# A split-fp16 3x3 convolution: from pairs of rows to fours of rows, with the masks ahead of the sparse step

## The chip, the cores and the metric

The kernel runs on one core of a Trainium2 chip. The metric is the device time in microseconds (us), here of the one core that runs. The engines are named as in the profile: PE (TensorE matmul), PEld (its weight load), DVE (VectorE), ACT (ScalarE), POOL (GpSimd), SP (SyncE). SPq and POOLq are the instructions by which SP and POOL issue DMAs.

## The reference

x is 16 images of 128 channels, 112 x 112, fp32; the weight is 128 x 128 x 3 x 3. Each image is normalized over 32 groups of 4 channels (mean and variance over 4 x 112 x 112). Of each four neighbouring channels of a pixel only the two of largest magnitude are kept, of the weights likewise. Then comes a 3 x 3 convolution with padding 1, the bias and the residual:

```python
def nm_sparsify_last(t, m=4, n=2):
    b = t.reshape(-1, m)
    a = jnp.abs(b)
    topv, _ = jax.lax.top_k(a, n)
    keep = (a >= topv[:, n - 1:n]) & (a != 0.0)
    return jnp.where(keep, b, 0.0).reshape(t.shape)

xs = sparsify_input(_gn(x))       # over the channels
ws = sparsify_weight(weight)      # over the input channels
out = x + conv(xs, ws, padding=1) + bias_p[None, :, None, None]
```

## The kernel before

An image is cut into 7 chunks of 16 rows (1792 pixels). A chunk t passes through these steps, each on one engine and in the order in which that engine's program is written; semaphores carry the dependencies.

- Statistics. ACT adds up the channel sums of a chunk in two passes (add_up, L429), 12 chunks ahead. Once an image DVE (finish_tuples, channel_stats, keep_means, keep_var, keep_scale) and PE (mean_products, var_product) make means and scales.
- The mask. The four channels of a block must lie in one partition, so the chunk is loaded a second time in another layout: SP issues four DMAs of 224 KB into xb (L261), one for each quarter of the pixels. There is one buffer xb. ACT takes the absolute value of x minus the mean in place (absolute, L385). DVE's compare (L567, L568, L570, L572) finds the pairwise minima and maxima, threshold (L578, L583) the second largest and from it mask_b. SP writes mask_b to DRAM (L266) and reads it back in the layout of channels as mask_c (L274). This is move_mask; between the two DMAs it issues the loads of the next chunk, since mask_b's chunk no longer needs xb.
- The sparse values. DVE's sparse (L592) makes z, ACT's high (L393) the fp16 high part in x16[:, 0], DVE's low (L598) the rest in x16[:, 1].
- The product. Both operands are split in a high and a low fp16 part. DVE's combine (L607 to L610) makes four sums and differences of rows for pairs of output rows. PE runs 88 products of up to 448 columns a chunk: for each half chunk (q = 0, 1) and each parity of rows nine high-high taps (main, L744), corrections with six products each, and two injections (L798, L800) of partial sums that ACT has read out of PSUM as m16 (keep_m1, L402; keep_both, L408).
- The end. ACT's evacuate (L418) scales the sums, adds the bias and writes half a chunk to stage. DVE's residual (L615) adds stage to xs. POOL then issues the store of the chunk (L361) and, when it has landed, the reload of the same place with the image after the next (L365).

Each engine walks over slots, one a chunk. In slot t DVE runs compare(t + 4), sparse(t + 3), threshold(t + 4), low(t + 3), combine(t + 2), residual(t); ACT runs absolute(t + 4) between the keeps and evacuate(t, 0), then more keeps, high(t + 3), add_up and evacuate(t, 1). Ahead of the first slot a prologue of about 90 us prepares weights, statistics and the first chunks; there the weights are sparsified on DVE, split on POOL, and turned on PE in 27 blocks.

## Time and profile before

| | |
|---|---|
| median of 3 runs | 2027.51 us (2025.94 to 2027.9) |
| profiled execution, span | 2017.2 us |
| busy: PE, DVE, ACT | 1894.1 us (94%), 1833.6 us (91%), 1207.9 us (60%) |
| POOL busy | 136.2 us (7%) |
| DMA | 362.39 MB, 180 GB/s in the mean |

The span runs from the first to the last instruction that the profiler recorded; the measured time holds some 10 us around it. "Busy" is the union of the times in which an engine had an instruction in work. An instruction's start to the start of the next one on the same engine is often a little less than its duration, as they overlap by some 0.1 us. In a row of a timeline the bracket at the end is the time the engine sat idle ahead of the instruction, and what ended it. The granted clock of PE is 1.00 at full speed (2.4 GHz), 0.5 at 1.2 GHz.

### The profile page before, as it was taken

To read this page: it belongs to the slowest core of one execution; us is meant where nothing else is said; L and a number is where in the kernel's file an instruction comes from. 1 tells how busy PE (TensorE), PEld (TensorE's weight loads), DVE (VectorE), ACT (ScalarE), POOL (GpSimd) and SP (SyncE) were. 2 spreads that over 40 slices of the span, in tenths; PEclk is the share of its full clock that TensorE was granted. 3 is DMA by queue.
4 is the path that set the end of the run, shared out by engine and by line. 5 is a ranking of instruction groups with operands and counts; after the bars stand their busy time and mean duration, and the time that the engine had idled before them with its cause. 6 is when DMAs were issued, how large, how long until landed. Compare 5 with 4: busy or idle time off the path is not lost.

```text
span 2017.2 us, 27523 instructions
## 1 busy us (share of the span) xinstructions
PE 1894.1 (94%) x9979; PEld 971.5 (48%) x9979; DVE 1833.6 (91%) x1772; ACT 1207.9 (60%) x1348; POOL 136.2 (7%) x247
## 2 busy tenths in 40 slices
PE   0599999999999999999999999999999999999998
PEld 0244544555445545444545454445544555455554
DVE  7999998999999999999999999899999999999992
ACT  4656666666666656656666665666656666664442
POOL 4000000000000000000000000000000000000000
PEclk9799999999999999999999999999999999999999
DMA  8466666666566666666665665656666566654431
GB/s 255 144 182 186 190 192 177 190 192 187 183 186 184 190 182 187 185 181 192 191 191 182 187 191 180 191 178 192 180 185 193 185 192 185 188 177 129 139 114 73
DMA packets 173030, 362.39 MB, mean 180 GB/s; under 512 B 72032, under 2 KB 144096, under 8 KB 172896
## 3 DMA queue, kind: packets, MB, share of 16 engines
q1 hardware_dynamic: 140640, 155.00, 31.8%
q0 software_dynamic: 32256, 205.54, 27.4%
q8 instruction: 92, 1.51, 0.3%
q14 instruction: 42, 0.34, 0.1%
HBM read 232.03 MB, written 128.45 MB: 179 GB/s over the span
## 4 chain that ended last, share of the span: by engine, by line
DVE 38%; DMA 21%; issue 17%; SPq 11%; ACT 8%; PE 4%; DVEq 0%; POOL 0%; POOLq 0%; ACTq 0%
DMA xb<-x 21%; DVE mask_b L583 11%; SPq L261 10%; ACT xb L385 8%; DVE tmp L567 6%; DVE tmp L568 5%; DVE tmp L578 3%; PE banks L744 3%; DVE tmp L572 3%; DVE x L598 2%; SPq L266 1%; DVE tmp L570 1%; DVE v L608 1%; DVE v L609 1%; DVE v L610 1%
## 5 line engine op out<-in xcount | busy, mean ns | idle before, releaser
L744 PE MATMUL banks<-x,w_hi 128*128 128x444 f16 (+3 forms) x4032 | 835.1, 352 | 0.0
L744 PE MATMUL banks<-v,w_sum 128*128 128x444 f16 (+1 forms) x2688 | 583.3, 353 | 21.7 <-DVE v L610 19.3
L744 PEld LDWEIGHTS banks<-x,w_hi 128*128 128x128 f16 x4032 | 395.7, 98 | 368.2 <-issue 3.7
L385 ACT ACTIVATE xb<-xb,params 128x1792 f32<-128x1792 f32 x110 | 196.8, 1789 | 510.7 <-DMA xb<-x 505.3
L744 PEld LDWEIGHTS banks<-v,w_sum 128*128 128x128 f16 x2688 | 263.0, 99 | 264.3 <-issue 25.4
L429 ACT ACTIVATE junk<-xs,shift 128x1792 f16<-128x1792 f32 x214 | 379.7, 1774 | 7.2 <-DMA xs<-x 6.6
L744 PE MATMUL banks<-v,w_lo 128*128 128x444 f16 (+1 forms) x1344 | 328.5, 353 | 44.5 <-ACT m L408 43.1
L393 ACT ACTIVATE x<-z,params 128x1792 f16<-128x1792 f32 x112 | 200.4, 1790 | 215.8 <-DVE z L592 215.8
L744 PE MATMUL banks<-v,w_hi 128*128 128x444 f16 (+1 forms) x1344 | 328.3, 353 | 0.0
L418 ACT ACTIVATE stage<-banks,bias_s,w_pow 128x896 f32<-128x896 f32 x224 | 241.8, 1080 | 34.6 <-PE banks L800 27.5
L615 DVE TENSOR_TENSOR xs<-xs,stage 128x1792 f32<-128x1792 f32 x112 | 226.1, 2019 | 23.4 <-ACT stage L418 23.4
L598 DVE SCALAR_TENSOR_TENSOR x<-z,params,x 128x1792 f16<-128x1792 f32 x112 | 232.7, 2078 | 1.9 <-ACT x L393 1.9
L592 DVE SCALAR_TENSOR_TENSOR z<-xs,params,mask_c 128x1792 f32<-128x1792 f32 x112 | 232.9, 2079 | 0.3 <-DMA mask_c<-mask_dram 0.3
L583 DVE TENSOR_TENSOR mask_b<-xb,tmp 128x1792 uint8<-128x1792 f32 x110 | 223.9, 2036 | 3.8
L567 DVE TENSOR_TENSOR tmp<-xb 128x896 f32<-128x896 f32 x110 | 120.0, 1091 | 109.6 <-ACT xb L385 109.4
L744 PEld LDWEIGHTS banks<-v,w_lo 128*128 128x128 f16 x1344 | 124.4, 98 | 187.1 <-ACT m L408 81.4
L744 PEld LDWEIGHTS banks<-v,w_hi 128*128 128x128 f16 x1344 | 131.6, 98 | 123.0
L361 POOL DMA_DIRECT2D out<-xs x112 | 60.2, 537 | 1431.0 <-DVE xs L615 1419.4
L607 DVE TENSOR_TENSOR v<-x 128x1792 f16<-128x1792 f16 x112 | 122.3, 1092 | 22.1 <-PE banks L800 10.3
L402 ACT ACTIVATE m<-banks 128x448 f16<-128x448 f32 x224 | 120.1, 536 | 13.9 <-PE banks L744 13.6
L610 DVE TENSOR_TENSOR v<-x 128x1792 f16<-128x1792 f16 x112 | 121.5, 1085 | 0.0
L608 DVE TENSOR_TENSOR v<-x 128x1792 f16<-128x1792 f16 x112 | 121.5, 1085 | 0.0
(84 smaller groups left out, 1027.5 us busy)
## 6 DMA issues: line engine op xcount, KB each, us to landing
xs<-x POOLq DMA_DIRECT2D x112, 896.0 KB, 4.8
out<-xs POOLq DMA_DIRECT2D x112, 896.0 KB, 3.8
xb<-x SPq DMA_DIRECT2D x440, 224.0 KB, 4.0
mask_dram<-mask_b SPq DMA_DIRECT2D x112, 224.0 KB, 2.1
mask_c<-mask_dram SPq DMA_DIRECT2D x112, 224.0 KB, 4.2
stage<-x SPq DMA_DIRECT2D x4, 224.0 KB, 7.3
xs<-x SPq DMA_DIRECT2D x4, 224.0 KB, 7.8
v<-weight SPq DMA_DIRECT2D x1, 576.0 KB, 3.6
```

What stands on the lines that cost most here:

```text
L261: sp.dma_start(dst[GROUPS * q:GROUPS * (q + 1), :, :], x_block[b, :, :, px]).then_inc(done, 16)
L385: nc.scalar.activation(blk, blk, ACT.Abs, bias=params[:, p, 1:2], scale=1.0).then_inc(abs_done, 1)
L393: nc.scalar.activation(rows(0, k), z[:, :], ACT.Copy, scale=params[:, p, 2:3]).then_inc(hi_done, 1)
L418: nc.scalar.activation(dst, src, ACT.Identity, bias=bias_s[:, 0:1], scale=w_pow[:, 3:4]).then_inc(set_free, 1)
L429: nc.scalar.activation(junk[:, :], xs[:, p, pix(k)], ACT.Square if square else ACT.Identity, bias=shift[:, 0:1], scale=1.0, accum_out=sums ...
L567: V.tensor_tensor(tmp[:, 0:2, :], blk[:, 0:2, :], blk[:, 2:4, :], ALU.min).then_inc(pair_min, 1)
L583: V.tensor_tensor(mask_b[:, :, :], blk, tmp[:, 1:2, :].to_broadcast([P, BLOCK, QPIX]), ALU.is_ge).then_inc(mask_done, 1)
L592: V.scalar_tensor_tensor(out=z[:, :], in0=xs[:, p, pix(k)], scalar=params[:, p, 0:1], in1=mask_c[:, :], op0=ALU.subtract, op1=ALU.mult).th ...
L598: V.scalar_tensor_tensor(out=rows(1, k), in0=z[:, :], scalar=params[:, p, 2:3], in1=rows(0, k), op0=ALU.mult, op1=ALU.subtract).then_inc(l ...
L608: V.tensor_tensor(v16[:, ring, 1], d1, d2, ALU.add)
L615: V.tensor_tensor(xs[:, p, pix(k)], xs[:, p, pix(k)], stage[:, :, :].rearrange("p h w -> p (h w)"), ALU.add).then_inc(stage_free, 1)
L744: return nc.tensor.matmul(dst[:, :, u:v], w, src[:, :, u + dx:v + dx], start=start, stop=stop, skip_group_check=True)
```

## The change

Products. Output rows are taken in fours (FOURS = 4 fours a chunk, one PSUM bank for each row of the four, 448 columns). Five row products with combined filters (W0, WB, W1, WC, W2 and the low parts L0 to LUE, all in w_all) replace the pairs. The product of the middle filter with the sum of two neighbouring rows (shared_product) is made once and copied by ACT to the bank of the second row that needs it (seed, PSUM to PSUM). The corrections of high and low parts go through differences of rows (diff_product), and a product made ahead of the others (pre_products, one slot early) is kept by ACT (keep_pre), subtracted on DVE (pre_diff) and injected (add_pre). A chunk takes 80 products. Each chunk uses one unit of four banks; there are two units.

DVE. combine is replaced by pair_sums (fp32 sums of neighbouring rows of z, 896 elements), sum_low (their low part; the high part is ACT's sum_high), near_diffs (ef, 1792 fp16 elements, and f1, 896), far_diffs (g3, 896) and pre_diff (448).

Order. In slot t DVE now runs compare(t + 3) and threshold(t + 3), then sparse(t + 2), pair_sums, near_diffs(t + 1), low(t + 2), sum_low, far_diffs(t + 1), pre_diff(t + 1), residual(t). SP writes a mask as soon as it is made, waits for the sparse step of the chunk before, and then issues the loads of the next chunk. ACT runs two seeds, both add_ups, high(t + 2), sum_high, keep_pre(t + 1), absolute(t + 4), evacuate(t, 0), evacuate(t, 1). The mask's place in DRAM is doubled. In the prologue the weights move from the place of v16 to parts of x16, the weight sums take nine steps on POOL, and 39 blocks are turned.

The diff, cut to the functions named here:

```diff
-            def move_mask(c, following):
+            def move_mask(c, odd, following):
                 sp.wait_ge(mask_done, c + 1)
-                sp.dma_start(mask_out, mask_b[:, :, :].rearrange("p j n -> p (j n)")).then_inc(mask_out_done, 16)
+                sp.dma_start(mask_out[odd], mask_b[:, :, :].rearrange("p j n -> p (j n)")).then_inc(mask_out_done, 16)
+                if not isinstance(c, int) or c > 0:
+                    sp.wait_ge(z_done, c)
                 if following is not None:
                     load_block(*following, xb[:, :, :], xb_loaded)
                 sp.wait_ge(mask_out_done, 16 * (c + 1))
-                if isinstance(c, int) and c == 1:
-                    sp.wait_ge(z_done, 1)
-                sp.dma_start(mask_c[:, :].rearrange("p (q n) -> p q n", q=QUARTERS), mask_in).then_inc(mask_moved, 16)
+                sp.dma_start(mask_c[:, :].rearrange("p (q n) -> p q n", q=QUARTERS),
+                             mask_in[odd]).then_inc(mask_moved, 16)
...
+                if exists(t + 3):
+                    fi, fp, fk = ahead(i, p, s, 4)
+                    move_mask(t + 3, 1 - unit_of(p, s), (2 * fi + fp, fk) if exists(t + 4) else None)
...
+            def sum_high(c, i, p, k):
+                act.wait_ge(sum_done, c + 1)
+                nc.scalar.activation(s16[:, unit_of(p, k), 0], s_view, ACT.Copy,
+                                     scale=params[:, p, 2:3]).then_inc(sum_hi_done, 1)
...
+            def keep_pre(t, p, s):
+                act.wait_ge(pre_done, t + 1)
+                nc.scalar.activation(kept16[:, :, :], banks[:, unit_of(p, s), 1:3, 0:YPIX], ACT.Copy,
+                                     scale=MSCALE).then_inc(pre_kept, 1)
+            def seed(t, p, s, n):
+                act.wait_ge(shared_done, 2 * t + n + 1)
+                nc.scalar.activation(banks[:, unit_of(p, s), 3 * n, 0:YPIX], banks[:, unit_of(p, s), 1 + n, 0:YPIX],
+                                     ACT.Copy).then_inc(seeded, 1)
...
+            def evacuate(t, p, s, n):
+                act.wait_ge(half_done, 2 * t + n + 1)
+                if n == 0:
                     act.wait_ge(stage_free, t + 1)
-                dst = stage[:, q * QROWS:(q + 1) * QROWS, :].rearrange("p (r e) w -> p e r w", e=2)
-                src = banks[:, bank_set(p, s, q), :, 0:TPIX].rearrange("p e (r w) -> p e r w", w=W)
+                dst = stage[:, :, :].rearrange("p (g e) w -> p e g w", e=4)[:, 2 * n:2 * n + 2]
+                src = banks[:, unit_of(p, s), 2 * n:2 * n + 2, 0:YPIX].rearrange("p e (g w) -> p e g w", w=W)
                 nc.scalar.activation(dst, src, ACT.Identity, bias=bias_s[:, 0:1],
-                                     scale=w_pow[:, 3:4]).then_inc(set_free, 1)
+                                     scale=w_pow[:, 3:4]).then_inc(half_free, 1)
...
-                fi, fp, fk = ahead(i, p, s, 12)
+                fi, fp, fk = ahead(i, p, s, 11)
                 before = sums_before(2 * fi + fp, fk)
-                keep_both(t, p, s, 0)
-                keep_m1(t, p, s, 1)
-                if s == 3 and exists(t + CHUNKS):
+                seed(t, p, s, 0)
+                seed(t, p, s, 1)
+                if exists(t + 11):
+                    add_up(fi, fp, fk, False, before)
+                    add_up(fi, fp, fk, True, before + 1)
+                if s == 4 and exists(t + CHUNKS):
                     square_root(b + 1)
+                if exists(t + 2):
+                    high(t + 2, *ahead(i, p, s, 2))
+                    sum_high(t + 2, *ahead(i, p, s, 2))
+                if exists(t + 1):
+                    ni, nq, nk = ahead(i, p, s, 1)
+                    keep_pre(t + 1, nq, nk)
                 if exists(t + 4):
                     absolute(t + 4, *ahead(i, p, s, 4))
-                if exists(t + 12):
-                    add_up(fi, fp, fk, False, before)
                 evacuate(t, p, s, 0)
-                keep_both(t, p, s, 1)
-                if exists(t + 1):
-                    ni, nq, nk = ahead(i, p, s, 1)
-                    keep_m1(t + 1, nq, nk, 0)
-                if exists(t + 3):
-                    high(t + 3, *ahead(i, p, s, 3))
-                if exists(t + 12):
-                    add_up(fi, fp, fk, True, before + 1)
                 evacuate(t, p, s, 1)
...
             def compare(c, blk=xb[:, :, :]):
                 dve.wait_ge(abs_done, c + 1)
-                if isinstance(c, int) and 1 <= c < 4:
+                if not isinstance(c, int) or c > 0:
                     dve.wait_ge(mask_done, c)
+                if not isinstance(c, int) or c > 1:
+                    dve.wait_ge(sum_lo_done, c - 1)
...
+            def pair_sums(c):
+                dve.wait_ge(z_done, c + 1)
+                zp = z[:, :].rearrange("p (g j e w) -> p e j g w", j=2, e=2, w=W)
+                V.tensor_tensor(s_view, zp[:, 0], zp[:, 1], ALU.add).then_inc(sum_done, 1)
...
+            def sum_low(c, i, p, k):
+                dve.wait_ge(sum_hi_done, c + 1)
+                V.scalar_tensor_tensor(out=s16[:, unit_of(p, k), 1], in0=s_view, scalar=params[:, p, 2:3],
+                                       in1=s16[:, unit_of(p, k), 0], op0=ALU.mult,
+                                       op1=ALU.subtract).then_inc(sum_lo_done, 1)
...
+            def near_diffs(c, k):
+                dve.wait_ge(lo_done, c + 1)
+                four = x16[:, :, 1 + k * CROWS:1 + (k + 1) * CROWS, :].rearrange("p a (g h j) w -> p a h g (j w)",
+                                                                                 h=2, j=2)
+                V.tensor_tensor(ef[:, :, :, :], four[:, :, 1], four[:, :, 0], ALU.subtract)
+                V.tensor_tensor(f1[:, :, :, :], xrow(slice(0, 2), k, -1), xrow(slice(0, 2), k, 1), ALU.subtract)
+            def far_diffs(c, k, lows):
                 dve.wait_ge(lo_done, lows)
-                ring = (p * CHUNKS + k) % 2
-                d0, d1, d2, d3 = (x16[:, :, k * CROWS + n:k * CROWS + n + CROWS - 1:2, :] for n in range(4))
-                V.tensor_tensor(v16[:, ring, 0], d0, d2, ALU.subtract)
-                V.tensor_tensor(v16[:, ring, 1], d1, d2, ALU.add)
-                V.tensor_tensor(v16[:, ring, 2], d2, d1, ALU.subtract)
-                V.tensor_tensor(v16[:, ring, 3], d3, d1, ALU.subtract).then_inc(v_done, 1)
+                V.tensor_tensor(g3[:, :, :, :], xrow(slice(0, 2), k, 4), xrow(slice(0, 2), k, 2),
+                                ALU.subtract).then_inc(diffs_done, 1)
+            def pre_diff(c):
+                dve.wait_ge(pre_kept, c + 1)
+                V.tensor_tensor(d16[:, :], kept16[:, 1, :], kept16[:, 0, :], ALU.subtract).then_inc(d_done, 1)
...
             def residual(t, k, p):
-                dve.wait_ge(set_free, QUADS * (t + 1) + SETS)
+                dve.wait_ge(half_free, 2 * (t + 1) + 2)
...
             def slot(i, b, p, s, t):
                 more = exists(t + CHUNKS)
-                if exists(t + 4):
-                    compare(t + 4)
+                if exists(t + 3):
+                    compare(t + 3)
+                if s == 3 and more:
+                    keep_means(b + 1, 1 - p, 1 - unit_of(p, s), 1)
+                if s == 4 and more:
+                    keep_var(b + 1, 1 - unit_of(p, s), 1)
+                if exists(t + 3):
+                    threshold(t + 3)
+                if exists(t + 2):
+                    sparse(t + 2, *ahead(i, p, s, 2))
+                    pair_sums(t + 2)
+                if exists(t + 1):
+                    ni, nq, nk = ahead(i, p, s, 1)
+                    dve.wait_ge(corr_done, t + 1)
+                    near_diffs(t + 1, nk)
+                if exists(t + 2):
+                    low(t + 2, *ahead(i, p, s, 2))
+                    sum_low(t + 2, *ahead(i, p, s, 2))
+                if exists(t + 1):
+                    far_diffs(t + 1, nk, t + 3 if exists(t + 2) else t + 2)
                 if s == 2 and more:
-                    keep_means(b + 1, 1 - p, bank_set(p, s, -1))
-                if s == 3 and more:
+                    finish_tuples(b + 1, sums_before(b + 2, 0))
+                if exists(t + 1):
+                    pre_diff(t + 1)
+                if s == 4 and more:
                     keep_scale(b + 1, 1 - p)
-                if exists(t + 3):
-                    sparse(t + 3, *ahead(i, p, s, 3))
-                if exists(t + 4):
-                    threshold(t + 4)
-                if exists(t + 3):
-                    low(t + 3, *ahead(i, p, s, 3))
-                if s == 1 and more:
-                    finish_tuples(b + 1, sums_before(b + 2, 0))
                 if s == 2 and more:
-                    keep_var(b + 1, bank_set(p, s, 0))
-                if exists(t + 2):
-                    dve.wait_ge(quad_done, QUADS * (t + 1))
-                    combine(t + 2, *ahead(i, p, s, 2), t + 4 if exists(t + 3) else t + 3)
-                if s == 1 and more:
                     channel_stats()
-                if s == 1 and exists(t + 2 * CHUNKS):
+                if s == 2 and exists(t + 2 * CHUNKS):
                     keep_shift(i + 1, p)
                 residual(t, s, p)
...
+            def pre_products(p, s):
+                for y, j, f_lo in ((1, 2, LUE), (2, 1, LUO)):
+                    dst = row_bank(p, s, y)
+                    three_taps(dst, WU, xrow(1, s, j), start=True)
+                    ins = three_taps(dst, f_lo, xrow(0, s, j), stop=True)
+                ins.then_inc(pre_done, 1)
+            def shared_product(p, s, n):
+                dst, sums2 = row_bank(p, s, 1 + n), s16[:, unit_of(p, s), :, n]
+                three_taps(dst, W1, sums2[:, 0])
+                three_taps(dst, W1, sums2[:, 1])
+                three_taps(dst, L1, sums2[:, 0], stop=True).then_inc(shared_done, 1)
+            def diff_product(p, s, y, f_hi, f_lo, diff):
+                dst = row_bank(p, s, y)
+                three_taps(dst, f_hi, diff[:, 1])
+                return three_taps(dst, f_lo, diff[:, 0], stop=True)
+            def add_pre(p, s, y, sign):
+                return nc.tensor.matmul(banks[:, unit_of(p, s), y, 0:YPIX], inject_s[:, sign, :], d16[:, :],
+                                        start=False, stop=True, skip_group_check=True)
+            def main(p, s, y, f_a, j_a, f_b, j_b):
+                dst = row_bank(p, s, y)
+                three_taps(dst, f_a, xrow(0, s, j_a))
+                return three_taps(dst, f_b, xrow(0, s, j_b), stop=True)
...
-                second_step(t, p, s, 0)
-                if s == 3 and more:
-                    pe.wait_ge(negmean_kept, b + 2)
-                first_step(t, p, s, 1)
-                last_step(t, p, s, 0)
-                if s == 2 and more:
-                    pe.wait_ge(set_free, QUADS * t + SETS)
-                    mean_products(b + 1, bank_set(p, s, -1))
-                second_step(t, p, s, 1)
-                if s == 3 and more:
-                    pe.wait_ge(var_eps, b + 2)
+                pe.wait_ge(pre_kept, t + 1)
+                shared_product(p, s, 0)
+                shared_product(p, s, 1)
+                if s in (3, 4) and more:
+                    pe.wait_ge(half_free, 2 * t + 1)
+                    if s == 3:
+                        mean_products(b + 1, 1 - unit_of(p, s), 1)
+                    else:
+                        var_product(b + 1, 1 - unit_of(p, s), 1)
+                pe.wait_ge(seeded, 2 * t + 1)
+                pe.wait_ge(diffs_done, t + 1)
+                diff_product(p, s, 1, WNC, LNC, e_diff)
+                diff_product(p, s, 0, W0, L0, f1)
+                pe.wait_ge(seeded, 2 * t + 2)
+                diff_product(p, s, 2, WB, LB, f3_diff)
+                diff_product(p, s, 3, W2, L2, g3)
+                pe.wait_ge(d_done, t + 1)
+                add_pre(p, s, 0, 0)
+                add_pre(p, s, 3, 1).then_inc(corr_done, 1)
                 if exists(t + 1):
-                    pe.wait_ge(v_done, t + 2)
                     ni, nq, nk = ahead(i, p, s, 1)
-                    first_step(t + 1, nq, nk, 0)
-                last_step(t, p, s, 1)
-                if s == 2 and more:
-                    pe.wait_ge(set_free, QUADS * t + SETS + 1)
-                    var_product(b + 1, bank_set(p, s, 0))
+                    if s == 3 and more:
+                        pe.wait_ge(negmean_kept, b + 2)
+                    if s == 4 and more:
+                        pe.wait_ge(var_eps, b + 2)
+                    pe.wait_ge(half_free, 2 * t + 2)
+                    pre_products(nq, nk)
+                main(p, s, 0, W0, -1, WB, 1)
+                main(p, s, 1, WC, 0, W2, 2).then_inc(half_done, 1)
+                main(p, s, 2, W0, 1, WB, 3)
+                main(p, s, 3, WC, 2, W2, 4).then_inc(half_done, 1)
```

## Rows read from the trace of the kernel before

**Rows 1.** The page, busy time, share of span and instructions of each engine

```profile
PE 1894.1 (94%) x9979; PEld 971.5 (48%) x9979; DVE 1833.6 (91%) x1772; ACT 1207.9 (60%) x1348; POOL 136.2 (7%) x247
```

**Rows 2.** The page, the chain that ended last, its shares by line

```profile
DMA xb<-x 21%; DVE mask_b L583 11%; SPq L261 10%; ACT xb L385 8%; DVE tmp L567 6%; DVE tmp L568 5%; DVE tmp L578 3%; PE banks L744 3%; DVE tmp L572 3%; DVE x L598 2%; SPq L266 1%; DVE tmp L570 1%; DVE v L608 1%; DVE v L609 1%; DVE v L610 1%
```

**Rows 3.** The chain in order of time: start us, us, what

```profile
1018.83 0.33 SPq L266
...
1019.34 0.59 SPq L261
...
1025.93 1.80 ACT xb L385
```

**Rows 4.** Timeline of DVE, one slot: start us, us, engine, line, operation

```profile
1011.05 1.09 DVE L567 TENSOR_TENSOR tmp<-xb 128x896 f32<-128x896 f32 x1 [1.23 <-ACT xb L385]
1012.06 1.08 DVE L568 TENSOR_TENSOR tmp<-xb 128x896 f32<-128x896 f32 x1
1013.06 0.62 DVE L570 TENSOR_TENSOR tmp<-tmp 128x448 f32<-128x448 f32 x1
1013.59 0.62 DVE L572 TENSOR_TENSOR tmp<-tmp 128x448 f32<-128x448 f32 x1
1014.13 2.08 DVE L592 SCALAR_TENSOR_TENSOR z<-xs,params,mask_c 128x1792 f32<-128x1792 f32 x1
1016.12 0.62 DVE L578 TENSOR_TENSOR tmp<-tmp 128x448 f32<-128x448 f32 x1
1016.78 2.02 DVE L583 TENSOR_TENSOR mask_b<-xb,tmp 128x1792 uint8<-128x1792 f32 x1
1018.72 2.08 DVE L598 SCALAR_TENSOR_TENSOR x<-z,params,x 128x1792 f16<-128x1792 f32 x1
...
1024.92 2.02 DVE L615 TENSOR_TENSOR xs<-xs,stage 128x1792 f32<-128x1792 f32 x1
1027.75 1.09 DVE L567 TENSOR_TENSOR tmp<-xb 128x896 f32<-128x896 f32 x1 [0.81 <-ACT xb L385]
```

**Rows 5.** Timeline, DVE, first compare of the slots

```profile
92.28 1.09 DVE L567 TENSOR_TENSOR tmp<-xb 128x896 f32<-128x896 f32 x1
```

**Rows 6.** Timeline of ACT in the same slot

```profile
1009.23 1.79 ACT L385 ACTIVATE xb<-xb,params 128x1792 f32<-128x1792 f32 x1 [4.69 <-DMA xb<-x]
...
1012.69 1.08 ACT L418 ACTIVATE stage<-banks,bias_s,w_pow 128x896 f32<-128x896 f32 x1
1013.67 0.53 ACT L408 ACTIVATE m<-banks 128x448 f16<-128x448 f32 x1
```

**Rows 7.** Timeline of a slot with a slow load, POOL, SP and ACT

```profile
1344.57 0.53 POOL L365 DMA_DIRECT2D xs<-x  x1 [4.05 <-DMA out<-xs]
...
1347.95 3.33 SPq L261 DMA_DIRECT2D xb<-x  x4
...
1356.01 1.79 ACT L385 ACTIVATE xb<-xb,params 128x1792 f32<-128x1792 f32 x1 [5.71 <-DMA xb<-x]
```

**Rows 8.** The page, DMA issues: count, KB each, us to landing

```profile
xs<-x POOLq DMA_DIRECT2D x112, 896.0 KB, 4.8
```

**Rows 9.** Timeline of POOL in the slot of rows 4

```profile
1015.17 0.53 POOL L365 DMA_DIRECT2D xs<-x  x1 [4.03 <-DMA out<-xs]
1027.72 0.55 POOL L361 DMA_DIRECT2D out<-xs  x1 [12.02 <-DVE xs L615]
```

**Rows 10.** Timeline, DVE, the last residual

```profile
2009.79 2.02 DVE L615 TENSOR_TENSOR xs<-xs,stage 128x1792 f32<-128x1792 f32 x1 [11.66 <-ACT stage L418]
```

**Rows 11.** The answer for line L261, time of one load to its landing

```profile
DMA to landing us min/median/max: 3.3/4.0/9.7
```

**Rows 12.** Timeline of PE after an idle of 2 us

```profile
92.89 0.74 PE L744 MATMUL banks<-v,w_lo 128*128 128x448 f16 x3 [2.13 <-ACT m L408]
...
94.28 3.30 PE L744 MATMUL banks<-x,w_hi 128*128 128x448 f16 x9
```

**Rows 13.** Windows: busy time by engine, granted clock, DMA share, GB/s

```profile
93.00:97.00 4.00, 4.00 (x14) 1.71 (x13) 4.00 (x5) 0.26 (x1) 0.00 (x0) 0.60 0.00 0
```

More of the change, by code:

```diff
@@ L137, in conv_kernel @@
[L137 to L147 removed]
+        late = 1 + 3 * CROWS
@@ L452, in _ @@
             high(1, 0, 0, 1)
+            sum_high(1, 0, 0, 1)
+            act.wait_ge(consts_in, 80)
+            keep_pre(0, 0, 0)
             for k in (2, 3):
@@ L674, in _ @@
             sparse(0, 0, 0, 0)
+            pair_sums(0)
             keep_shift(0, 1)
+            low(0, 0, 0, 0)
+            sum_low(0, 0, 0, 0)
             compare(2, first_blocks[2])
+            threshold(2, first_blocks[2])
+            sparse(1, 0, 0, 1)
+            pair_sums(1)
             dve.wait_ge(zeroed, 2)
-            low(0, 0, 0, 0)
-            sparse(1, 0, 0, 1)
-            threshold(2, first_blocks[2])
+            near_diffs(0, 0)
             low(1, 0, 0, 1)
-            dve.wait_ge(w_turned, len(turned))
```

291 lines of the change are left out of this document (132 added, 159 removed).

## The prediction, made before the changed kernel was run

> **What bounds the kernel now.** The page's busy line comes first: PE is busy 94% of the span, DVE 91%, ACT 60% [rows 1]. It invites the reading that fewer matmuls save time. The page's chain says otherwise: the transfer xb<-x is 21% of it, its issue on SP (L261) 10%, the Abs on xb 8%, then come the lines of the mask work on DVE; PE has 3% [rows 2]. Followed in time it is one loop through the single buffer xb. The mask of a chunk is done at 1016.78 + 2.02 = 1018.80 [rows 4] and frees xb; SP issues the mask's write at 1018.83 and four loads from 1019.34; Abs can start at 1025.93 [rows 3]; the compare starts at 1027.75 after DVE sat idle 0.81 us for it, 16.70 us after the compare before [rows 4]. That idle is what this loop has over DVE's own work. PE's 1894.1 us for 9979 products [rows 1] are 0.19 us each, so its 88 products a chunk are 16.7 us. Three limits lie together. Slots that also carry statistics or meet a slow load are longer: the first slot's compare starts at 92.28 [rows 5], the span ends at 2017.2, and 112 slots between them make 17.2 us each.
>
> **PE.** The change has 80 products a chunk (pre 12, shared 18, differences 24, injections 2, main 24): 80 x 0.19 = 15.2 us, 1.5 less than now, if PE set the end.
>
> **DVE.** All steps are from rows 4, start to start. Out go four combines between L598's end at 1020.80 and the residual at 1024.92: 4.1 us. In come the ef difference, of the form of one combine, 1.0; f1 and g3, each of half that size, 0.55 (at least a quarter, 0.27; at most a whole, 1.1); pair_sums, 896 fp32 elements as L567, 1.0; sum_low, half of L598, 1.05; pre_diff, 448 f16 elements, 0.3 (0.2 to L570's 0.62). That is 4.45. Threshold now follows compare directly and waits for L572's end, 0.1 more. The new slot: compare up to L578 3.26, L578 0.66, mask 1.94, z with the wait of pair_sums for it 2.1, pair_sums 1.0, near differences 1.55, low 2.0, sum_low 1.05, g3 0.55, pre_diff 0.3, residual 1.94: 16.4 us. If nothing else ended last, DVE would hold the kernel just below the 16.7 of now.
>
> **ACT.** Out: four keeps of 0.53. In: sum_high and keep_pre (896 elements each; L418's 1.08 is the upper end) and two seeds of 0.53 [rows 6]. About 1 us more on an engine that is busy 60%. It is the order of its queue that counts.
>
> **The order, which decides.** In slot t the new SP program waits for z_done = t+3, which is the sparse step of chunk t+2, before it issues the loads of chunk t+4. DVE comes to that step after compare(t+3) and threshold(t+3). ACT has absolute(t+4) ahead of both evacuations of chunk t. DVE's residual(t) waits for both evacuations, and compare(t+4), the first step of slot t+1, is queued behind it. All this is one closed loop; with the compare at 0:
>
> 1. To L578's start 1.01 + 1.00 + 0.53 + 0.72 = 3.26, L578 0.66, mask 1.94, z 2.08 to its end: 7.94 [rows 4]. Statistics put five small operations ahead of it in two slots of seven, 0.1 a slot.
> 2. To the first load: 0.03 for the release and 0.18 of register work (L266 to L261 is 0.51, of which L266 itself is 0.33 [rows 3]): 8.15. The mask's write is issued at 3.9 now, off this path.
> 3. First load issued to Abs started: 6.59 us in rows 3 (1019.34 to 1025.93), 8.06 in a slow slot (1347.95 to 1356.01) [rows 7]. What differs is how long the reload xs<-x, 4.8 us from its issue [rows 8], still runs beside it: issued at 1015.17 [rows 9] it overlaps the first case by 0.6 us, at 1344.57 the second by 1.4. In the new order POOL issues the store 0.8 after the residual's end (1026.94 to 1027.72), and the reload 4.6 later (4.03 idle behind the store's 0.54) [rows 9]: at 5.4 and running to 10.2, an overlap of 2.1 us. Against this, the mask's write no longer goes beside the reload. I take 7.4, between the two rows, with 6.6 and 8.5 as ends.
> 4. Abs 1.79, first evacuation 0.98 to the start of the next operation, second 1.08 to its end, 0.03 to DVE [rows 6, 4], residual 1.94, as L583 to its follower [rows 4]: 5.82.
>
> Sum: 7.94 + 0.1 + 0.21 + 7.4 + 5.82 = 21.5 us a slot against 17.2. The loop of before holds neither the wait for z behind the mask nor the evacuations and the residual.
>
> **What hides the new work.** DVE has 21.5 - 16.4 = 5 us idle ahead of the residual: pair_sums, the second split, the differences and pre_diff cost nothing, even at their upper ends (1.1 more for f1 and g3, 0.3 for pre_diff). With that cover gone each would cost its whole price. The wait for corr_done ahead of the near differences at 8.9 is free: the second seed is done at about -1, and 24 + 2 products take PE to 4 at the latest. On ACT high runs from 8.0 to 9.7, sum_high to 10.7, keep_pre to 11.7, and Abs can't start before 15.5. PE waits for keep_pre from 10.5, ends the shared products at 15.1 and then waits till about 20 for the seeds, which stand on ACT behind the evacuations: 6 us idle in two gaps. The 8 products saved lie in that idle time.
>
> **Sum for the kernel.** Ahead of the first slot (92.28 [rows 5]) the change takes away one compare and threshold (5.9), sparse and low of chunk 2 (4.1) and eight combines (8.2) and adds two pair_sums, two sum_lows, the differences and pre_diff (6.5): 80.6. The weights (nine steps on GpSimd for six, 39 turned blocks for 27) are ready later, which costs between 0 and 10; I take 85. 108 slots follow that have a load and an Abs. The last four have none: 16.6 us for the first, PE's 15.2 for each other, minus what overlaps, and from the last evacuation to the end 7.4 us (2009.79 [rows 10] to 2017.2): together 63. 85 + 108 x 21.5 + 63 = 2470. The median of the runs, 2027.51, is 10.3 over the profiled span of 2017.2: 2480 us. With the load at 6.6 it is 20.7 a slot and 2394 us, at 8.5 22.6 and 2599.
>
> A rule on the price of a load: the Trainium skill, page "DMA: Bandwidth & Descriptors", section "Anatomy of one DMA — SWDGE (gpsimd) path", gives a DMA as 2.0 us plus its bytes at 436 GB/s. For the 0.9 MB of a chunk that is an estimate of 4.1 us where the sum has 7.4, and the kernel would take 2124 us. The trace speaks against it for these loads, which are four DMAs issued one after the other: 6.59 and 8.06 us.
>
> **Rivals.**
> - A, faster: an engine is the bound and the load is hidden. By DVE's 16.4 and 0.1 for statistics: 85 + 108 x 16.5 + 63 + 10 = 1940 us. For it: the busy shares of rows 1, and the 8 products less. Against: the loop without its load is 14.1 us, so this decides at a load of 2.4 us (3.1 for the time of now), and no single landing is under 3.3 [rows 11], with three issues ahead of the last. It would need a load that doesn't wait for z, or a residual that doesn't wait for Abs. Chance 0.04, and 0.01 for a time equal to now's by accident.
> - B, slower by less: the queue is emptier per us, and the load takes 3.5 to 6.5 us: 2050 to 2370. For it: the smallest landing of 3.3 against the median of 4.0 [rows 11]. Against: the issues of four loads stay, and both rows are longer. Chance 0.05.
> - C, much slower: TensorE's clock. After 2.13 us of idle at 92.89 nine products took 3.30 us (0.37 each) [rows 12], and the granted clock over 93 to 97 was 0.60 [rows 13], so most of it ran at the lower level of 1.2 GHz. The new slot has a longer gap every time. From the second seed PE has 19.5 us to finish 62 products for the second evacuation; at full clock they take 11.8, all at the low one 22.9. A low stretch up to 15 us is covered, and the one seen lasted about 4. If the clock stayed low throughout, 80 x 0.37 and the seeds' 1.5 would make 31 us a slot, some 3500 us. Chance 0.07 together with anything else above 2610. The Trainium skill, page "TensorE: Matmul & The Clock Gate", section "HAM oscillation — how this bites in real kernels", says that a wait in each tile makes each tile start at half clock; this trace shows one such start, and with one in each slot the sum stays where it is, since the slack is larger.
> - D, the forecast: 2370 to 2610, chance 0.83.
>
> **How the numbers follow.** The range takes the ends of the load, 2394 and 2599, and ten to twenty us for the prologue; 0.17 lies outside. A difference under 0.2% (4 us) can't be told from none. Faster 0.04 (A), same 0.01, slower 0.95 (B, C, D).
>
> **What would show it.** In the changed profile ACT's idle ahead of Abs is released by DMA xb<-x and ends some 15.6 us after the compare; DVE has about 5 us of idle ahead of the residual, released by the evacuation, and none ahead of the compare; the chain has the evacuation and the residual beside xb; PE is busy near 70% with waits on ACT's keeps and seeds, DVE near 77%. If DVE is busy over 95%, A is right; if PE is over 90% with a granted clock near 0.5, C is. If the first load to Abs is under 6.5 or over 8.5, step 3 is mis-sized.

## The result, and the profile after

The changed kernel takes 2480.97 us in the median of 4 runs (2479.27 to 2486.54), against 2027.7 us of the kernel before: a ratio of 1.2246 (95% interval 1.2225 to 1.2266). The forecast was 2480, and the closed loop that it named is what the trace shows. Not every term was right, though: the span was forecast at 2470 us and is 2484.9, and a wrong step from span to median makes up for these 15 us (below).

The page of the changed kernel: span, busy times, granted clock by slice, the chain by line, the time of DMAs to landing.

```profile
span 2484.9 us, 26262 instructions
...
PE 1941.2 (78%) x9099; PEld 940.9 (38%) x9099; DVE 1891.8 (76%) x1987; ACT 1323.2 (53%) x1353; POOL 139.2 (6%) x250
...
PEclk9898888898998888989889888988989998999999
...
DMA xb<-x 22%; DVE z L597 9%; ACT stage L424 9%; SPq L265 9%; DVE tmp L575 5%; DVE tmp L576 5%; DVE tmp L585 3%; DVE tmp L580 2%; DVE tmp L578 2%; PE banks L768 1%; DVE mask_b L589 1%; DVE parts L517 0%; DVE xs L637 0%; DMA xs<-x 0%; DVE x L607 0%
...
xs<-x POOLq DMA_DIRECT2D x112, 896.0 KB, 5.3
...
xb<-x SPq DMA_DIRECT2D x440, 224.0 KB, 4.6
mask_dram<-mask_b SPq DMA_DIRECT2D x112, 224.0 KB, 5.3
```

Beside [rows 1] and [rows 2]: PE and DVE both fell from over 90% to under 80% of the span, while the busy us of both rose a little. The chain still begins with xb<-x, but now holds z (L597) and the evacuation (L424), which it didn't before. Abs and most of the residual stand there as "issue" (27% of the span on that page). A load lands after 4.6 us instead of 4.0, the mask's write after 5.3 instead of 2.1, the reload after 5.3 instead of 4.8 [rows 8, 11].

One slot of DVE, from residual to residual; it answers to [rows 4]:

```profile
994.01 2.02 DVE L637 TENSOR_TENSOR xs<-xs,stage 128x1792 f32<-128x1792 f32 x1 [5.39 <-ACT stage L424]
997.57 1.09 DVE L575 TENSOR_TENSOR tmp<-xb 128x896 f32<-128x896 f32 x1 [1.53 <-issue]
...
1001.60 2.03 DVE L589 TENSOR_TENSOR mask_b<-xb,tmp 128x1792 uint8<-128x1792 f32 x1
1003.54 2.08 DVE L597 SCALAR_TENSOR_TENSOR z<-xs,params,mask_c 128x1792 f32<-128x1792 f32 x1
1005.65 1.09 DVE L603 TENSOR_TENSOR tmp<-z 128x896 f32<-128x896 f32 x1
1006.66 1.08 DVE L621 TENSOR_TENSOR ef<-x 128x1792 f16<-128x1792 f16 x1
1007.66 0.62 DVE L622 TENSOR_TENSOR f<-x 128x896 f16<-128x896 f16 x1
1008.20 2.08 DVE L607 SCALAR_TENSOR_TENSOR x<-z,params,x 128x1792 f16<-128x1792 f32 x1
1010.19 1.15 DVE L612 SCALAR_TENSOR_TENSOR s<-tmp,params,s 128x896 f16<-128x896 f32 x1
1011.26 0.62 DVE L627 TENSOR_TENSOR g<-x 128x896 f16<-128x896 f16 x1
1011.79 0.38 DVE L632 TENSOR_TENSOR d<-kept 128x448 f16<-128x448 f16 x1
1016.94 2.02 DVE L637 TENSOR_TENSOR xs<-xs,stage 128x1792 f32<-128x1792 f32 x1 [4.76 <-ACT stage L424]
1018.88 1.09 DVE L575 TENSOR_TENSOR tmp<-xb 128x896 f32<-128x896 f32 x1
```

The idle of 4.76 us stands ahead of the residual (L637) and is released by the evacuation; none stands ahead of the compare at 1018.88. From L589 to L632 no idle is listed. Now the other engines over this slot and the next one (POOL's reload, SP's mask write and loads, Abs, evacuations, PE's first product after the seeds):

```profile
1002.16 0.53 POOL L369 DMA_DIRECT2D xs<-x  x1 [4.80 <-DMA out<-xs]
...
1003.65 0.32 SPq L269 DMA_DIRECT2D mask_dram<-mask_b  x1
...
1005.81 2.86 SPq L265 DMA_DIRECT2D xb<-x  x4
...
1013.14 1.79 ACT L391 ACTIVATE xb<-xb,params 128x1792 f32<-128x1792 f32 x1 [3.97 <-DMA xb<-x]
1014.84 2.06 ACT L424 ACTIVATE stage<-banks,bias_s,w_pow 128x896 f32<-128x896 f32 x2
...
1017.39 1.31 PE L768 MATMUL banks<-ef,w_all 128*128 128x448 f16 x6 [2.97 <-ACT banks L415]
...
1024.36 0.54 POOL L369 DMA_DIRECT2D xs<-x  x1 [4.07 <-DMA out<-xs]
...
1027.09 2.92 SPq L265 DMA_DIRECT2D xb<-x  x4
...
1036.20 1.79 ACT L391 ACTIVATE xb<-xb,params 128x1792 f32<-128x1792 f32 x1 [5.73 <-DMA xb<-x]
...
1040.45 2.42 PE L768 MATMUL banks<-ef,w_all 128*128 128x448 f16 x6 [6.34 <-ACT banks L415]
```

The first load is issued at 1005.81, 8.24 after the compare at 997.57; Abs starts 7.33 later, in the next slot 9.11 later (1027.09 to 1036.20), and each time both evacuations and the residual follow it directly. Over all slots behind the first few the loop adds up: 8.24 from the compare to the first load, 7.62 to Abs, 5.82 from Abs to the next compare make 21.68 us, and the slot is 21.67. In the kernel before the same three are 8.47, 6.93 and 1.90, together 17.3. Of the 4.4 us that a slot grew, 3.9 are thus the evacuations and the residual, 0.7 the load, and the first piece became 0.2 shorter.

### The profile page after: what moved, and what is told of

It reads as the page before. It is cut to its first block, busy times and chain, and to the rows that moved or that the text cites. A ratio compares the mean times of both kernels' runs of the same rounds, so it can differ in the third digit from the quotient of the medians.

```text
span 2484.9 us, 26262 instructions
## 1 busy us (share of the span) xinstructions
PE 1941.2 (78%) x9099; PEld 940.9 (38%) x9099; DVE 1891.8 (76%) x1987; ACT 1323.2 (53%) x1353; POOL 139.2 (6%) x250
## 4 chain that ended last, share of the span: by engine, by line
DVE 30%; issue 27%; DMA 23%; ACT 9%; SPq 9%; PE 1%; ACTq 1%; DVEq 1%; POOL 0%; POOLq 0%
DMA xb<-x 22%; DVE z L597 9%; ACT stage L424 9%; SPq L265 9%; DVE tmp L575 5%; DVE tmp L576 5%; DVE tmp L585 3%; DVE tmp L580 2%; DVE tmp L578 2%; PE banks L768 1%; DVE mask_b L589 1%; DVE parts L517 0%; DVE xs L637 0%; DMA xs<-x 0%; DVE x L607 0%
## 5 line engine op out<-in xcount | busy, mean ns | idle before, releaser
L768 PE MATMUL banks<-x,w_all 128*128 128x444 f16 (+1 forms) x4032 | 784.5, 353 | 2.8 <-DVE x L607 2.8
L768 PE MATMUL banks<-ef,w_all 128*128 128x444 f16 (+1 forms) x1344 | 399.4, 448 | 349.1 <-ACT banks L415 349.1
L637 DVE TENSOR_TENSOR xs<-xs,stage 128x1792 f32<-128x1792 f32 x112 | 226.9, 2025 | 527.8 <-ACT stage L424 527.8
L768 PEld LDWEIGHTS banks<-x,w_all 128*128 128x128 f16 x4032 | 395.2, 98 | 373.5 <-DVE x L607 3.3
L768 PE MATMUL banks<-s,w_all 128*128 128x444 f16 (+1 forms) x2016 | 405.3, 356 | 43.6 <-ACT kept L410 31.8
L768 PEld LDWEIGHTS banks<-ef,w_all 128*128 128x128 f16 x1344 | 150.3, 119 | 559.6 <-ACT banks L415 386.2
L768 PEld LDWEIGHTS banks<-s,w_all 128*128 128x128 f16 x2016 | 195.6, 98 | 239.9 <-ACT kept L410 45.0
L424 ACT ACTIVATE stage<-banks,bias_s,w_pow 128x896 f32<-128x896 f32 x224 | 231.9, 1082 | 12.9 <-PE banks L768 12.9
L768 PE MATMUL banks<-f,w_all 128*128 128x444 f16 (+1 forms) x672 | 233.3, 508 | 0.0
L589 DVE TENSOR_TENSOR mask_b<-xb,tmp 128x1792 uint8<-128x1792 f32 x110 | 223.3, 2030 | 13.0
L597 DVE SCALAR_TENSOR_TENSOR z<-xs,params,mask_c 128x1792 f32<-128x1792 f32 x112 | 232.9, 2080 | 0.0
L768 PE MATMUL banks<-g,w_all 128*128 128x444 f16 (+1 forms) x672 | 145.7, 353 | 0.0
L612 DVE SCALAR_TENSOR_TENSOR s<-tmp,params,s 128x896 f16<-128x896 f32 x112 | 128.3, 1146 | 0.0
L603 DVE TENSOR_TENSOR tmp<-z 128x896 f32<-128x896 f32 x112 | 122.3, 1092 | 3.9
```

What stands on the lines that cost most here:

```text
L424: nc.scalar.activation(dst, src, ACT.Identity, bias=bias_s[:, 0:1], scale=w_pow[:, 3:4]).then_inc(half_free, 1)
L589: V.tensor_tensor(mask_b[:, :, :], blk, tmp[:, 0:1, :].to_broadcast([P, BLOCK, QPIX]), ALU.is_ge).then_inc(mask_done, 1)
L597: V.scalar_tensor_tensor(out=z[:, :], in0=xs[:, p, pix(k)], scalar=params[:, p, 0:1], in1=mask_c[:, :], op0=ALU.subtract, op1=ALU.mult).th ...
L612: V.scalar_tensor_tensor(out=s16[:, unit_of(p, k), 1], in0=s_view, scalar=params[:, p, 2:3], in1=s16[:, unit_of(p, k), 0], op0=ALU.mult, o ...
L637: V.tensor_tensor(xs[:, p, pix(k)], xs[:, p, pix(k)], stage[:, :, :].rearrange("p h w -> p (h w)"), ALU.add).then_inc(stage_free, 1)
L768: ins = nc.tensor.matmul(dst[:, :, u:v], w_all[:, f, dx + 1, :], src[:, :, u + dx:v + dx], start=start and n == 0, stop=stop and n == 2, s ...
```

## The experiments

Each ran with the kernel before on the same chip, three rounds; the ratio of each is to that (2024.37, 2022.84 and 2017.86 us in three sessions). "A slot" is the mean distance of the compares, "the load" the mean time from the first of the four issues of xb<-x to Abs, both worked out from the slots of the timeline behind the first few. In the changed kernel they are 21.7 and 7.62 us. A trace is of one execution and can lie some us off the median (12 in "loads early": 2452.16). The edits are to the changed kernel except where the text says otherwise.

| run | median us | ratio (95% interval) | slot | load |
|---|---|---|---|---|
| kernel before | 2027.7 | 1 | 17.3 | 6.93 |
| changed kernel | 2480.97 | 1.2246 (1.2225 to 1.2266) | 21.7 | 7.62 |
| Abs last | 2047.32 | 1.0119 (1.009 to 1.0147) | 17.6 | 7.26 |
| loads early | 2463.76 | 1.2173 (1.2149 to 1.2197) | 21.4 | 8.92 |
| eight more products | 2495.0 | 1.2337 (1.2303 to 1.2371) | 21.7 | 7.63 |
| reload late | 2393.41 | 1.1816 (1.178 to 1.1851) | 20.8 | 6.78 |
| loads early, reload late | 2230.12 | 1.1028 (1.101 to 1.1046) | 19.3 | 6.82 |
| all three | 1986.03 | 0.9825 (0.9808 to 0.9841) | 17.0 | 7.11 |
| all three, eight more | 2003.07 | 0.9931 (0.9908 to 0.9953) | 17.1 | 7.46 |
| Abs last, reload late | 2013.96 | 0.9979 (0.9962 to 0.9997) | 17.3 | 6.94 |
| before, masks first | 2160.41 | 1.0684 (1.0666 to 1.0702) | 18.6 | 8.97 |
| before, masks first, reload late | 2175.75 | 1.0758 (1.074 to 1.0776) | 18.7 | 7.06 |

**Abs last.** Theory: load, Abs, two evacuations and the residual lie one behind the other. Rival: PE with its lower clock sets the slot.

```diff
-                if exists(t + 4):
-                    absolute(t + 4, *ahead(i, p, s, 4))
                 evacuate(t, p, s, 0)
                 evacuate(t, p, s, 1)
+                if exists(t + 4):
+                    absolute(t + 4, *ahead(i, p, s, 4))
```

> The changed kernel with ACT's absolute(t+4) behind both evacuations of slot t and no longer ahead of them. Loop theory (load, Abs, two evacuations and the residual lie one behind the other): the evacuations and the residual (3.8 us from Abs's end to the next compare) leave the loop. What stays is compare to z's end 8.1, load 7.6 to 8, Abs 1.8: 17.7 to 18.3 us a slot, 2060 to 2130 us in all. Rival (TensorE's lower granted clock of 0.90 and its waits set the slot): ACT's order changes nothing for it, over 2400 us.

2047.32 us, 13 under the expected range: one operation moved takes back 434 of the 453 us. The slot is 17.6, somewhat under what was expected, as the load is 7.26 and not 7.6 to 8. From Abs to the next compare it is 2.07 us in the mean where it was 5.82, which is 3.75 of the 4.1 us that a slot lost. The waits of 57 slots (us in total, times, longest) show the loop through xb as the bound again, as in the kernel before: Abs waits for the load and the compare for Abs, and DVE's wait for the evacuation isn't among them any more.

```profile
ACT xb L391 <- DMA xb<-x: 80.6, 48, 3.4
...
DVE tmp L575 <- ACT xb L391: 31.8, 38, 2.3
```

**Loads early.** Only the read of the mask still needs the sparse step; its semaphore is now counted into the one that SP waits for, and DVE's wait on that one is raised alike.

```diff
                 sp.wait_ge(mask_done, c + 1)
                 sp.dma_start(mask_out[odd], mask_b[:, :, :].rearrange("p j n -> p (j n)")).then_inc(mask_out_done, 16)
-                if not isinstance(c, int) or c > 0:
-                    sp.wait_ge(z_done, c)
                 if following is not None:
                     load_block(*following, xb[:, :, :], xb_loaded)
-                sp.wait_ge(mask_out_done, 16 * (c + 1))
+                sp.wait_ge(mask_out_done, 32 * c + 16)
...
                 if not isinstance(c, int) or c > 0:
-                    dve.wait_ge(mask_out_done, 16 * c)
+                    dve.wait_ge(mask_out_done, 32 * c - 16)
...
             def pair_sums(c):
                 dve.wait_ge(z_done, c + 1)
+                dve.sem_inc(mask_out_done, 16)
```

> The changed kernel with the four loads of xb issued right behind the mask's write, not behind the sparse step; only the read of the mask still waits for that step. Loop theory: the first load moves from 8.2 us after the compare to 6.6, so 1.6 us a slot less if the load keeps its 7.6 us (2300 us); it now runs wholly beside the reload, so up to 9 us is possible, which would give back all but 0.2 (2450 us). Expected 2340. Rival (clock and PE): unchanged, 2481 within 10.

2463.76, only 17 us less: above even the 2450 that the expectation had priced for loads of 9 us, and nearer to the rival's 2481 than to the 2340 expected. The time alone doesn't tell the two apart; the trace does. In it the first load goes out 1.6 us sooner (6.62 after the compare instead of 8.24), as the theory said, and takes 1.3 us longer. The timeline of one slot and the page's time to landing:

```profile
1016.36 0.54 POOL L367 DMA_DIRECT2D xs<-x  x1 [4.05 <-DMA out<-xs]
...
1017.48 3.05 SPq L265 DMA_DIRECT2D xb<-x  x4
...
1027.35 1.79 ACT L389 ACTIVATE xb<-xb,params 128x1792 f32<-128x1792 f32 x1 [4.86 <-DMA xb<-x]
```

```profile
xb<-x SPq DMA_DIRECT2D x440, 224.0 KB, 6.1
```

The reload starts 1.1 us ahead of the loads, and Abs starts 9.87 us after the first of them; the median load lands after 6.1 us.

**Reload late.** POOL holds the reload back till the loads of the slot have landed.

```diff
                     pool.wait_ge(stored[p][s], 16 * (i + 1))
+                    pool.wait_ge(xb_loaded, 64 * (t + 4))
                     pool.dma_start(xs[:, p, pix(s)], x_chan[b + 2, :, pix(s)]).then_inc(x_loaded[p][s], 16)
```

> The changed kernel in which POOL's reload xs<-x waits until the loads of xb of that slot have landed. If the reload beside the loads is what makes them 7.6 us in the mean in place of 6.6, a slot falls by about 1 us: 2370 to 2390. If the loads are long for another reason (their order, the mask's read), unchanged: 2481 within 10.

2393.41, with a load of 6.78: 3 us over the expected range. On its page:

```profile
xb<-x SPq DMA_DIRECT2D x440, 224.0 KB, 4.0
mask_dram<-mask_b SPq DMA_DIRECT2D x112, 224.0 KB, 1.9
```

The load lands in 4.0 again, the mask's write in 1.9 instead of 5.3. So both the loads and the mask's write were stretched by the reload beside them.

**Both of these.** The edits together.

> Both edits of the two runs before at once, on the changed kernel: the loads of xb right behind the mask's write, the reload xs<-x after they have landed. Alone the first gave 17 us, its loads having grown from 7.62 to 8.92 us, the second 88 us with loads of 6.78. Theory (the loads have a time of their own of 6.6 to 6.8 us when no reload runs beside them, and the first load's time of issue counts then): slot = 6.62 to the first load + 6.8 + 1.8 + evacuations and residual 4.0 = 19.2 us, 2225 us in all. Rival (something else keeps Abs at 15.6 us after the compare when the loads are early): the gains only add, 2376.

2230.12, 5 us from the theory and 146 from the rival, against gains of 17 and 88 alone. With no reload beside the loads, the earlier issue counts in full. Its timeline of one slot:

```profile
1007.30 1.08 DVE L574 TENSOR_TENSOR tmp<-xb 128x896 f32<-128x896 f32 x1
...
1013.89 2.83 SPq L265 DMA_DIRECT2D xb<-x  x4
...
1020.43 1.79 ACT L390 ACTIVATE xb<-xb,params 128x1792 f32<-128x1792 f32 x1 [1.54 <-DMA xb<-x]
...
1021.16 0.53 POOL L368 DMA_DIRECT2D xs<-x  x1 [12.46 <-DMA xb<-x]
...
1024.23 2.02 DVE L637 TENSOR_TENSOR xs<-xs,stage 128x1792 f32<-128x1792 f32 x1 [2.21 <-ACT stage L423]
...
1026.17 1.08 DVE L574 TENSOR_TENSOR tmp<-xb 128x896 f32<-128x896 f32 x1
```

From the compare: load at 6.59, Abs at 13.13, residual at 16.93, next compare at 18.87.

**All three.** Abs behind the evacuations, the loads right behind the mask's write, the reload after the loads.

> The changed kernel with all three: Abs behind the evacuations, loads right behind the mask's write, reload after the loads. Theory: the loop through xb is 6.62 + 6.8 + 1.8 = 15.2 us and no longer ends last; DVE's 16.4 and its statistics (0.3) set the slot: 16.8 us, 1970 us in all, faster than the kernel before. Rival (PE, whose seeds now wait behind Abs, with its lower clock after each wait): 17.5 us a slot as in the run with Abs last alone, 2045.

1986.03, 16 us over the theory and 59 under the rival: faster than the kernel before by 1.75%, the fastest version here. The slot is 17.0 instead of the expected 16.8. DVE is the bound: it is idle for 0.5 us a slot in the mean, and its share on the page is 95%:

```profile
PE 1760.2 (89%) x9099; PEld 878.9 (44%) x9099; DVE 1881.2 (95%) x1987; ACT 1318.5 (66%) x1353; POOL 142.4 (7%) x250
```

**Eight more products.** Two products with zero weights ahead of each row of main, so that a chunk has 88 again; they add zero. First in the changed kernel, then in the version with all three edits.

```diff
+                for _ in range(2):
+                    nc.tensor.matmul(dst, w_zero[:, :], xrow(0, s, j_a), start=False, stop=False, skip_group_check=True)
                 three_taps(dst, f_a, xrow(0, s, j_a))
```

> The changed kernel with eight more products a chunk, two ahead of each row of main, with zero weights (they add zero to the sums): 88 as before. Loop theory: they fall in PE's idle time of 5 us a slot, 2481 within 10. Rival (PE sets the slot): 8 x 0.19 x 112 = 170 us more, 2650.

2495.0, a ratio 0.0091 higher, which is 18 us of a price of 170. That is outside the 10 us of the expectation. The two ratios were not measured side by side, and the traces don't settle it: that of this run is of its fastest execution (2490.22), that of the changed kernel of its slowest (2486.54). In these two the slot and the load agree to 0.01 us; behind the last compare, in the four slots that have no load, it is 68.3 us to the end against 63.5. Where the rest of the 18 us lies was not found. The rival's 2650 is far off.

> The fastest version so far (Abs last, loads early, reload late; 17.0 us a slot) with eight more products a chunk of zero weights, 88 in all. If DVE's 16.4 us and the statistics hold the slot, as its busy share of 95% says: the 1.5 us fit into PE's idle time (89% busy, waits of 0.9 and 0.8 us on ACT) and little changes, 1985 to 2010 us. If PE is as near to the bound as in the kernel before, where 88 products made 94%: 15 to 17 waits of PE stay and add up, 18.2 us a slot, 2120 us.

2003.07, in the range expected if DVE holds the slot, and 0.0106 higher: 21 us, of which 6 lie behind the last compare (69.9 us against 63.5). Even where DVE holds the slot, eight products cost an eighth of their price. The busy line:

```profile
PE 1897.5 (95%) x9995; PEld 975.1 (49%) x9995; DVE 1884.0 (94%) x1987; ACT 1329.0 (66%) x1353; POOL 139.6 (7%) x251
```

**Abs last, reload late.** Both edits, without the early loads.

> The changed kernel with Abs last and the reload late, but with the loads still waiting for the sparse step. Loop theory: 8.24 to the first load + 6.8 + 1.8 = 16.9 us, just at DVE's 16.8: 17.0 to 17.2 us a slot, 1990 to 2015 us, so that the wait for the sparse step is nearly free once the two others are mended. Rival (the early loads are what the fastest version needs): 17.6 us as with Abs last alone, 2047.

2013.96, inside the expected range at its upper end. The loop through xb, 8.24 + 6.94 + 2.08 = 17.3, is just the slot. Taking away the wait of the loads for the sparse step, worth only 17 us in the changed kernel since the reload ate the gain, is worth about 0.0154 of the time here, by two ratios that were not measured side by side.

**Before, masks first.** The kernel before with the order of the change alone. With it goes what the order needs (cut here): two places for the mask in DRAM, and SP reads a mask back only when low of the chunk before has begun. The second run adds the late reload.

```diff
+                if exists(t + 4):
+                    threshold(t + 4)
                 if exists(t + 3):
                     sparse(t + 3, *ahead(i, p, s, 3))
-                if exists(t + 4):
-                    threshold(t + 4)
                 if exists(t + 3):
                     low(t + 3, *ahead(i, p, s, 3))
```

> The kernel before with only the order of the masks changed: threshold ahead of the sparse step, the mask's place in DRAM doubled, only the read of the mask waits for the sparse step. The loop through xb loses the sparse step (2.0 us), but the loads then start 2 us nearer to the reload and take some 8 us: 6.6 + 8 + 1.8 = 16.4 us, and PE needs 16.7. Expected 16.8 to 17.2 us a slot instead of 17.3: 1975 to 2020 us. If PE already set the slot of before: no change, 2027 within 5. If the load stayed at 6.9: 15.3 us, and PE's 16.7 gives 1970.

> The run above with the reload held back until the loads of xb have landed: the loop is 15.2 us, PE's 88 products (16.7 us) and DVE's 16.0 remain. Expected 1965 to 1985, PE being the bound. If the masks-first order alone already reaches that, the reload didn't cost there.

Both missed: 2160.41 and 2175.75, slower than before. The expectations had counted DVE's work and overlooked a wait. One slot of the first and the sum of that wait over 54 slots:

```profile
1009.42 2.08 DVE L589 SCALAR_TENSOR_TENSOR z<-xs,params,mask_c 128x1792 f32<-128x1792 f32 x1
...
1011.54 1.79 ACT L391 ACTIVATE x<-z,params 128x1792 f16<-128x1792 f32 x1 [5.08 <-DVE z L589]
...
1013.48 2.08 DVE L596 SCALAR_TENSOR_TENSOR x<-z,params,x 128x1792 f16<-128x1792 f32 x1 [1.98 <-ACT x L391]
```

```profile
DVE x L596 <- ACT x L391: 106.9, 54, 2.0
```

The sparse step ends, ACT's high takes 1.79 us from z, and low needs it: 1.98 us of idle on DVE. In the kernel before, threshold stood in that place and hid it (z at 1014.13, threshold, low at 1018.72 without idle [rows 4]). DVE's slot of before without its idle is 15.9 [rows 4]; 0.1 for the wait on L572 and 2.0 for low make 18.0; slots without statistics take 18.35 in the mean, all slots 18.6. No wait of DVE for the mask is listed, so its later read isn't the cause.

The second run has a load of 7.06 instead of 8.97, and its slots without statistics take 18.19: in these xb's loop was worth at most 0.16 us. That it is 15 us slower all the same has a cause of its own, which its expectation had overlooked too: once an image DVE's statistics need the first chunk of the reload, and this now comes late. DVE's waits between 110 and 1900 us:

```profile
DVE first_part L491 <- DMA xs<-x: 24.2, 14, 2.1
```

In the slots of the first run DVE doesn't wait for it; the 14 slots concerned take 21.5 us in the second and 19.6 in the first. The reload held back is thus not free where another step needs what it brings.

In the changed kernel pair_sums, ef and f1 fill the same place (L603 to L622), which is why masks first costs no such wait there.

## Why the prediction was right, point by point

**The loop.** Right, and shown: its three pieces add up to the slot in every run in which Abs stands ahead of the evacuations (changed kernel 21.68, loads early 21.35, reload late 20.83, both of these 19.25), and taking the evacuations and the residual out of it gives 434 us, holding back the reload and issuing the loads early give 88 and 17 alone and 251 together. One sentence on it was wrong: that the loop of before doesn't hold the wait for z. There z's 2.08 us stood on DVE between compare and threshold [rows 4], and the first load went out 8.47 us after the compare, where it is 8.24 now. Moving z behind the mask lengthened nothing; what lengthened the loop are the evacuations, the residual and the slower load.

**Its terms.** Steps 1 and 2: first load at 8.15 and 0.1 for statistics forecast, 8.24 measured. Step 3: 7.4 forecast, 7.62 measured. Its main reason, the reload beside the loads, held: the load is 6.78 without it. But its second sentence was wrong: the mask's write isn't issued at 3.9 ahead of the reload. That is where the mask operation starts; it ends at 6.06, so the write goes out at 6.08, beside the reload, and lands after 5.3 us. The slip argued the term down; that the write itself lengthens the loads isn't shown, for with the write beside them and no reload they take 6.78. Step 4: 5.82 forecast, 5.82 in the mean (5.74 from Abs at 1013.14 to the compare at 1018.88). The slot is 21.67 on average, forecast 21.5: 18.7 us in the sum, nearly all of it the load.

**The rest of the sum.** The first and the last compare and the last residual:

```profile
80.74 1.09 DVE L575 TENSOR_TENSOR tmp<-xb 128x896 f32<-128x896 f32 x1 [0.25 <-issue]
```

```profile
2421.43 1.08 DVE L575 TENSOR_TENSOR tmp<-xb 128x896 f32<-128x896 f32 x1
...
2477.52 2.02 DVE L637 TENSOR_TENSOR xs<-xs,stage 128x1792 f32<-128x1792 f32 x1 [10.86 <-ACT stage L424]
```

80.7 + 108 x 21.67 + 63.5 = 2484.9, the span. Forecast were 85, 21.5 and 63. The longer preparation of the weights cost nothing. The offset was wrong: 10.3 us were added for the distance of median and profiled span in the kernel before, but here the median lies 3.9 under the profiled span. In every execution on record that has both numbers, the measured time is 1.5 to 1.7 us over its own span (here 2486.54 over 2484.9), so the measured time doesn't hold some 10 us around the span, as the part ahead of the prediction has it. The 10.3 was a difference between executions: by 1.6 us, the profiled one of the kernel before took some 2019 us (an estimate), less than the 2025.94 to 2028.88 of the timed ones; that of the changed kernel was the slowest of four. So 18.7 and 0.5 too little in the slots and behind them were made up for by 4.3 too much ahead of them and 14.2 too much in the offset. The hit of 2480 against 2481 is luck to that extent; the range of 2370 to 2610 is what the reasoning bore.

**What hides the new work.** Right: 4.76 us of idle ahead of the residual against 5 forecast, 527.8 us over all slots. The prices, start to start in the slot shown: f1 0.54 and g3 0.53 against 0.55 each, pair_sums 1.01 against 1.0, sum_low 1.07 against 1.05, pre_diff 0.38 in duration against 0.3. PE's waits for the seeds were there as forecast, and adding eight products costs at most 18 of 170 us.

**Rivals.** A (an engine is the bound) fell with the idle times; it describes the version with all three edits, for which its 1940 us was 46 too low. B (shorter loads) fell: no mean is under 6.78. C, the clock, happened and was covered, as worked out. Between 110 and 2400 us PE sat idle for over 1 us ahead of its first difference products in 89 slots; the six products behind the gap took over 1.6 us in 68 of them, and in 47 of the 48 with a gap over 4 us. At full clock they take 1.31, as those at 1017.39 did after 2.97 us of idle; after 6.34 us those at 1040.45 took 2.42. But the 18 shared products at 1009.23 started slowly after only 2.84 us. The row, then windows over the three stretches, granted clock in the column behind the engines:

```profile
1009.23 5.20 PE L768 MATMUL banks<-s,w_all 128*128 128x448 f16 x18 [2.84 <-ACT kept L410]
...
1009.00:1014.00 5.00, 4.77 (x17) 2.09 (x18) 3.17 (x4) 1.03 (x2) 0.00 (x0) 0.66 0.74 149
1017.00:1023.00 6.00, 5.61 (x30) 2.95 (x31) 5.77 (x7) 4.44 (x6) 0.54 (x1) 1.00 0.37 153
1040.00:1044.00 4.00, 3.55 (x12) 1.56 (x13) 4.00 (x4) 3.97 (x5) 0.54 (x1) 0.59 0.04 18
```

So PE was busy 78% and not near 70%: its products took 1941.2 / 9099 = 0.213 us each instead of 0.190. It had the slack for this. The page has the idle of ACT ahead of the 224 evacuations, the place where PE would set the slot, and it is 12.9 us in all:

```profile
L424 ACT ACTIVATE stage<-banks,bias_s,w_pow 128x896 f32<-128x896 f32 x224 | 231.9, 1082 | 12.9 <-PE banks L768 12.9
```

The Trainium skill, page "TensorE: Matmul & The Clock Gate", section "HAM oscillation — how this bites in real kernels", tells of a kernel in which the wait of every tile makes the next one start at the low clock. In this trace the starts behind 6.34 us (0.59) and 2.84 us (0.66) agree with it, that behind 2.97 us (1.00) doesn't. The Trainium skill's fit on page "DMA: Bandwidth & Descriptors", section "Anatomy of one DMA — SWDGE (gpsimd) path", is for one DMA issued by GpSimd; the forecast's estimate from it, 4.1 us for a chunk's four loads by SP, is missed in every run here: 6.78 at best as a mean.

## What to carry to other kernels

When a change lowers the work of the busiest engines, first write the new order of every queue down as one chain: the place of one operation that waits for a DMA, ahead of two that don't, cost 434 us here, while eight products fewer of 88 were worth about 20. Count the waits that an operation hides, not only its work: threshold between z and low was filler, and moving it cost 2 us a chunk. Here the earlier issue of a load paid only when the transfer that runs beside it was moved too: 17 and 88 us alone, 251 together. And a time and a span are compared within one execution; the difference between two executions, 10 us here, is no overhead.

## What was not expected of the hardware

- A small DMA issued just behind a large one lands late: the mask's write of 224 KB, issued 1.5 and 0.6 us behind the reload of 896 KB in the two slots shown, landed after 5.3 us (median), as the reload did, and after 1.9 us without it.
- Loads that overlap the reload from their first us on take 8.92 us (loads early) in place of 6.82 (reload late too). Against the 7.62 of the changed kernel this ate 1.3 of the 1.6 us of their earlier issue.
- The granted clock stayed at 1.00 after 2.97 us of idle, and was 0.66 after 2.84 us and 0.59 after 6.34 us; in the kernel before it was 0.60 after 2.13 us [rows 12, 13]. The length of the gap alone doesn't tell it.
